# A graph layer kernel: the first layer's weights product in float16 halves, its place at source 43, and three small operations moved to GpSimd

**Trace summary.** How to read it: one execution, slowest core, us unless ns; L and a number is a source line. 1 busy time by engine, 2 the same in 40 slices (tenths; PEclk the granted TensorE clock), 3 DMA queues, 4 the chain that set the end, 5 groups by cost and what they waited for, 6 DMA issues and landing times.

```text
span 539.7 us, 18966 instructions
## 1 busy us (share of the span) xinstructions
PE 489.5 (91%) x7774; PEld 456.4 (85%) x7774; DVE 431.8 (80%) x1168; ACT 251.1 (47%) x704; POOL 152.4 (28%) x185
## 2 busy tenths in 40 slices
PE   0198997889999994999999999999999999999995
PEld 0076786778787884899999999999899999999995
DVE  4579999999999999788888778788666666666663
ACT  0177997899999994333333333333211111111111
POOL 3655776779898874000000000000000000000000
PEclk9998999999999998799999999999999999999999
DMA  3128310201111000000000000000000020011011
GB/s 71 52 65 123 52 53 14 54 14 53 34 34 41 2 3 1 2 2 3 3 2 2 2 3 1 4 2 3 1 4 2 2 41 2 2 19 26 1 27 18
DMA packets 18468, 11.41 MB, mean 21 GB/s; under 512 B 14449, under 2 KB 17025, under 8 KB 18382
## 3 DMA queue, kind: packets, MB, share of 16 engines
q1 hardware_dynamic: 17262, 7.48, 7.3%
q0 software_dynamic: 1120, 2.72, 1.9%
HBM read 6.74 MB, written 3.20 MB: 18 GB/s over the span
## 4 chain that ended last, share of the span: by engine, by line
DVE 35%; PE 33%; issue 19%; ACT 4%; SPq 2%; DMA 2%; POOL 2%; DVEq 0%; POOLq 0%
PE diff L811 26%; DVE los L558 10%; DVE mixed L594 9%; PE slab L753 3%; DVE work L682 2%; SPq L347 2%; PE diff L795 2%; DVE work L660 2%; ACT work L901 2%; DVE work L669 2%; DVE work L666 2%; DVE rdi_sc L673 1%; DVE stats L566 1%; PE diff L738 1%; DMA los<-in_dst_dram 1%
## 5 line engine op out<-in xcount | busy, mean ns | idle before, releaser
L811 PE MATMUL diff<-los,mixed 128*128 128x129 f16 x2401 | 159.9, 223 | 6.9 <-DVE los L639 6.3
L558 DVE TENSOR_TENSOR los<-mixed,iota_bank 128x6144 bf16<-128x6144 bf16 x49 | 161.3, 3340 | 0.0
L811 PEld LDWEIGHTS diff<-los,mixed 128*128 128x128 fp8e4 x2401 | 153.6, 101 | 9.0 <-issue 6.5
L811 PE MATMUL diff<-late,mixed 128*128 128x128 f16 x2401 | 150.7, 219 | 1.1 <-DVE late L685 1.1
L811 PEld LDWEIGHTS diff<-late,mixed 128*128 128x128 fp8e4 x2401 | 145.6, 99 | 2.0 <-DVE late L685 0.7
L753 PEld LDWEIGHTS slab<-hots,los 128*128 128x128 bf16 x2352 | 122.0, 100 | 22.6 <-ACT saved L849 6.8
L753 PE MATMUL slab<-hots,los 128*128 128x98 fp8e5 x2352 | 128.7, 211 | 6.3 <-DVE los L558 6.3
L840 ACT ACTIVATE hots<-diff 128x784 f16<-128x784 f32 x147 | 118.9, 851 | 11.8 <-PE diff L738 11.5
L594 DVE TENSOR_SCALAR mixed<-words 128x400 int32<-128x400 int32 x294 | 92.7, 371 | 0.0
L409 POOL TENSOR_SCALAR words<-saved 128x784 uint16<-128x784 uint16 x49 | 77.7, 1587 | 0.4
L738 PE MATMUL diff<-select,mixed 80*128 80x392 f16 x294 | 69.1, 342 | 6.7 <-DMA mixed<-rows 4.9
(11 more groups left out here) (125 smaller groups left out, 346.3 us busy)
## 6 DMA issues: line engine op xcount, KB each, us to landing
x_sb<-in_x_dram SPq DMA_DIRECT2D x4, 384.0 KB
rows_table<-rows SPq DMA_DIRECT2D x6, 252.0 KB, 2.4
mixed<-rows_table SPq DMA_DIRECT2D x18, 84.0 KB, 3.0
out_dram<-x_sb SPq DMA_DIRECT2D x8, 128.0 KB
los<-in_dst_dram SPq DMA_DIRECT2D x1, 750.0 KB
mixed<-rows SPq DMA_DIRECT2D x21, 12.0 KB, 1.8
out_dram<-x_sb SPq DMA_DIRECT2D x4, 80.0 KB
out_dram<-x_sb SPq DMA_DIRECT2D x4, 48.0 KB
```

Source lines behind the costliest of these rows:

```text
L558: nc.vector.tensor_tensor(out=los[:, b % LOS_RING].rearrange("e s (v t) -> e s v t", t=2), in0=key, in1=val, op=ALU.is_equal).then_inc(los ...
L811: ins = nc.tensor.matmul(acc[a][:, 0:width], tiles[:, a, q], parts[:, q, 0:width], start=(q == 0), stop=(q == BLOCKS - 1))
```

**Timings so far.**

| what | us |
|---|---|
| median of three runs | 538.64 |
| the profiled execution | 541.46 |
| its span in the trace | 539.7 |
| TensorE matmuls busy | 489.5 |
| TensorE weight loads busy | 456.4 |
| VectorE busy | 431.8 |
| ScalarE busy | 251.1 |
| GpSimd busy | 152.4 |

**Reference program.**

```python
def conv(x, W1, W2, src, dst):
    deg_out = clip(segment_sum(ones, src), 1.0)
    deg_in = clip(segment_sum(ones, dst), 1.0)
    norm = rsqrt(deg_out[src] * deg_in[dst])
    h_src, h_dst = x[src], x[dst]
    msg = (h_src @ W1 + h_src * h_dst @ W2) * norm[:, None]
    return x @ W1 + segment_sum(msg, dst)

h = maximum(layernorm(x), 0.0)
h = relu(conv(h, W1_1, W2_1, src, dst))
return x + conv(h, W1_2, W2_2, src, dst)
```

**Patch.** The first layer's weights are scaled and split into two float16 halves once (w0_parts). The turned pair is split likewise: ScalarE takes the high half of it, VectorE subtracts that from the accumulator for the low half, between its second and third unpacking operation. The product of the first layer is then four float16 matmuls (two halves by two parts). The scale of the weights moves from the factor of g1 to the weights, so h gets a factor that undoes it. Products are issued behind source 43 in both layers. ScalarE takes the sums of position n ahead of what it does with the product of n - 1 (except at the first position of the second layer). GpSimd takes s * h of both layers, the two small factors of a block, and the low part of g1.

```diff
...
 EARLY = 26
-LATE = 40
+LATE = 43
 
...
+    w0_parts = sb("w0_parts", [128, 2, D], FP16)
-    rdo_sc1 = sb("rdo_sc1", [128, BLOCKS], FP32)
-    rdi_sc1 = sb("rdi_sc1", [128, BLOCKS], FP32)
+    rdi_rdo = sb("rdi_rdo", [128, BLOCKS], FP32)
...
     pair = [work_f[:, (6 + 2 * i) * D:(8 + 2 * i) * D].rearrange("p (k f) -> p k f", k=2) for i in range(2)]
+    halves_t = [work[:, (10 + 2 * i) * D:(12 + 2 * i) * D].bitcast(FP16).rearrange("p (k f) -> p k f", k=2) for i in range(2)]
+    rdi_h = spread[:, 0]
+    w0_scaled = words_late[:, 1024:1024 + D]
     pair_t = [work_f[:, (10 + 2 * i) * D:(12 + 2 * i) * D] for i in range(2)]
...
 
+            def product(n):
+                b, a = n % BLOCKS, n % 2
+                pool.wait_ge(s_ready, n + 1)
+                if n >= 2:
+                    pool.wait_ge(t_ready, n - 1)
+                if n < BLOCKS:
+                    pool.wait_ge(h_ready, n + 1)
+                else:
+                    pool.wait_ge(z_used, min(n - BLOCKS + 1, BLOCKS))
+                nc.gpsimd.tensor_tensor(out=pair[a][:, 1], in0=s_sum[a], in1=h[:, b], op=ALU.mult).then_inc(product_ready, 1)
+
+            def factors(b):
+                pool.wait_ge(rdi_ready, b + 1)
+                nc.gpsimd.tensor_tensor(out=rdi_rdo[:, b:b + 1], in0=rdi[:, b:b + 1], in1=rdo[:, b:b + 1],
+                                        op=ALU.mult).then_inc(g_scale, 1)
+                nc.gpsimd.tensor_scalar(rdi_h[:, b:b + 1], rdi[:, b:b + 1], unscale1[:, 0:1], UNIT, ALU.mult,
+                                        ALU.mult).then_inc(h_scale, 1)
+
+            def low_part(b):
+                pool.wait_ge(hi1_ready, b + 1)
+                nc.gpsimd.tensor_tensor(out=parts1[:, b, D:2 * D], in0=g1[b % 2], in1=parts1[:, b, 0:D],
+                                        op=ALU.subtract).then_inc(parts1_ready, 1)
+
+            pool.wait_ge(rdo_kept, 1)
+            for n in range(POSITIONS):
+                if n == BLOCKS:
+                    low_part(n - 1)
+                product(n)
+                if n < BLOCKS:
+                    factors(n)
+                if 0 < n < BLOCKS:
+                    low_part(n - 1)
+
         @block.vector
...
                 v(nc.vector.tensor_scalar(unscale1[:], power[:], 2.0 ** -14 / UNIT, None, ALU.mult))
-
-            def unpack(n):
+                v(nc.vector.tensor_scalar(w0_scaled, wt[:, 0], scale1[:, 0:1], None, ALU.mult))
+                v(nc.vector.tensor_copy(w0_parts[:, 0], w0_scaled))
+                v(nc.vector.tensor_tensor(out=w0_parts[:, 1], in0=w0_scaled, in1=w0_parts[:, 0], op=ALU.subtract))
+
+            def unpack(n, fields=range(4)):
                 if n >= 2:
...
                     "p (q w) -> p q w", w=WORDS // 2)
-                for s in range(4):
+                for s in fields:
                     to = tile_words[:, n % 2, :, 8 * s:8 * s + 8]
...
                                                       ALU.bitwise_and)
-                ins.then_inc(tile_ready, 1)
+                if 3 in fields:
+                    ins.then_inc(tile_ready, 1)
 
...
             dve.wait_ge(deg_rooted, 1)
-            v(nc.vector.reciprocal(rdo[:], rdo[:]))
+            nc.vector.reciprocal(rdo[:], rdo[:]).then_inc(rdo_kept, 1)
+            dve.wait_ge(rdo_kept, 1)
             v(nc.vector.tensor_scalar(rdo_sc0[:], rdo[:], SC0, None, ALU.mult))
...
             dve.wait_ge(words_copied, BLOCKS)
-            nc.vector.tensor_scalar(rdo_sc1[:], rdo[:], scale1[:, 0:1], None, ALU.mult)
 
...
                     dve.wait_ge(t_ready, n - 1)
+                    dve.wait_ge(product_ready, n - 1)
                 nc.vector.scalar_tensor_tensor(s_sum[a], acc[a][:, D:2 * D], unscale, s_hi[a],
...
                                             ALU.max).then_inc(clip_ready, 1)
+                    dve.wait_ge(clip_ready, n + 1)
                 dve.wait_ge(s_ready, n + 1)
-                nc.vector.tensor_tensor(out=pair[a][:, 1], in0=s_sum[a], in1=h[:, b], op=ALU.mult)
-                if n < BLOCKS:
-                    dve.wait_ge(clip_ready, n + 1)
                 nc.vector.scalar_tensor_tensor(pair[a][:, 0], h[:, b], root[:, b:b + 1], s_sum[a],
...
                 if n < BLOCKS:
-                    v(nc.vector.reciprocal(rdi[:, b:b + 1], root[:, b:b + 1]))
-                    v(nc.vector.tensor_tensor(out=rdi_sc1[:, b:b + 1], in0=rdi[:, b:b + 1], in1=rdo_sc1[:, b:b + 1],
-                                              op=ALU.mult))
+                    nc.vector.reciprocal(rdi[:, b:b + 1], root[:, b:b + 1]).then_inc(rdi_ready, 1)
+
+            def low_turned(n):
+                a = n % 2
+                dve.wait_ge(t_hi_saved, n + 1)
+                nc.vector.tensor_tensor(out=halves_t[a][:, 1], in0=t_ps[a][:, 0:128], in1=halves_t[a][:, 0],
+                                        op=ALU.subtract).then_inc(t_lo_saved, 1)
 
...
                 if n < BLOCKS:
+                    dve.wait_ge(g_scale, n + 1)
                     if n >= 2:
-                        dve.wait_ge(hi1_ready, n - 1)
-                    nc.vector.tensor_scalar(g1[a], turn_z[a][:, 0:D], rdi_sc1[:, b:b + 1], 0.0,
+                        dve.wait_ge(parts1_ready, n - 1)
+                    nc.vector.tensor_scalar(g1[a], turn_z[a][:, 0:D], rdi_rdo[:, b:b + 1], 0.0,
                                             ALU.mult, ALU.max).then_inc(g1_ready, 1)
-                    dve.wait_ge(hi1_ready, n + 1)
-                    nc.vector.tensor_tensor(out=parts1[:, b, D:2 * D], in0=g1[a], in1=parts1[:, b, 0:D],
-                                            op=ALU.subtract).then_inc(parts1_ready, 1)
                 else:
...
                     if n + 2 < POSITIONS:
-                        unpack(n + 2)
+                        unpack(n + 2, (0, 1))
+                    if n < BLOCKS:
+                        low_turned(n)
+                    if n + 2 < POSITIONS:
+                        unpack(n + 2, (2, 3))
 
...
                 pe.wait_ge(pair_ready, n + 1)
+                pe.wait_ge(product_ready, n + 1)
                 if n >= 2:
-                    pe.wait_ge(t_saved, n - 1)
+                    pe.wait_ge(t_hi_saved, min(n - 1, BLOCKS))
+                    pe.wait_ge(t_lo_saved, min(n - 1, BLOCKS))
+                if n - 2 >= BLOCKS:
+                    pe.wait_ge(t_saved, n - 1 - BLOCKS)
                 nc.tensor.transpose(t_ps[a][:, 0:128], pair[a].rearrange("p k f -> p (k f)"),
...
                 a = n % 2
-                pe.wait_ge(t_saved, n + 1)
+                if n < BLOCKS:
+                    pe.wait_ge(t_lo_saved, n + 1)
+                else:
+                    pe.wait_ge(t_saved, n + 1 - BLOCKS)
                 if n >= 2:
...
                         pe.wait_ge(z_used, BLOCKS)
-                nc.tensor.matmul(turn_z[a][:, 0:D], pair_t[a], wt[:, n // BLOCKS], start=True,
-                                 stop=True).then_inc(z_ready, 1)
+                if n < BLOCKS:
+                    for half in range(2):
+                        for part in range(2):
+                            ins = nc.tensor.matmul(turn_z[a][:, 0:D], halves_t[a][:, half], w0_parts[:, part],
+                                                   start=(half + part == 0), stop=(half + part == 2))
+                    ins.then_inc(z_ready, 1)
+                else:
+                    nc.tensor.matmul(turn_z[a][:, 0:D], pair_t[a], wt[:, 1], start=True, stop=True).then_inc(z_ready, 1)
 
...
 
+            def save_layer(n):
+                act.wait_ge(g1_ready, n + 1)
+                nc.scalar.activation(parts1[:, n, 0:D], g1[n % 2], ACT.Copy).then_inc(hi1_ready, 1)
+                act.wait_ge(h_scale, n + 1)
+                act.wait_ge(pair_ready, n + 1)
+                act.wait_ge(product_ready, n + 1)
+                nc.scalar.activation(h[:, n], turn_z[n % 2][:, 0:D], ACT.Relu, scale=rdi_h[:, n:n + 1]).then_inc(z_used, 1)
+
             def keep_positive(n):
...
                     act.wait_ge(z_ready, n - 1)
-                nc.scalar.activation(pair_t[n % 2], t_ps[n % 2][:, 0:128], ACT.Copy).then_inc(t_saved, 1)
+                if n < BLOCKS:
+                    nc.scalar.activation(halves_t[n % 2][:, 0], t_ps[n % 2][:, 0:128], ACT.Copy).then_inc(t_hi_saved, 1)
+                else:
+                    nc.scalar.activation(pair_t[n % 2], t_ps[n % 2][:, 0:128], ACT.Copy).then_inc(t_saved, 1)
 
...
                     save_t(n - 1)
-                    if n - 1 < BLOCKS:
-                        act.wait_ge(g1_ready, n)
-                        nc.scalar.activation(parts1[:, n - 1, 0:D], g1[(n - 1) % 2], ACT.Copy).then_inc(hi1_ready, 1)
-                        nc.scalar.activation(h[:, n - 1], turn_z[(n - 1) % 2][:, 0:D], ACT.Relu,
-                                             scale=rdi[:, n - 1:n]).then_inc(z_used, 1)
+                if n == BLOCKS:
+                    save_layer(n - 1)
                 if n < POSITIONS:
...
```

(13 more changed lines are left out.)

**Forecast.** TensorE was taken to bound both layers. From 538.6 us, adding 1.6 for the layer boundary and 0.6 for the weight split, less 1.0 for half the product's possible gain, gave 539.8 us, range 536.0 to 543.0.

**Effect.** About level: a run takes 0.32% less time than it did.

The changed kernel took 536.99 us (median of 12 runs, 536.08 to 540.71) against 538.62 us before in the same runs, a ratio of 0.9968 with a 95% interval of 0.9955 to 0.9981: faster by some 1.7 us, where 1.2 us slower had been forecast. The profiled execution took 537.48 us, its span is 535.9 us. The profiled execution of the kernel before (541.46 us) lay 2.8 us above its median and was late before any line of the change had run: VectorE's large comparison behind its first look at the weights began at 52.23 us, in the kernel after at 50.22 us. So the two traces are compared stretch by stretch and not by their spans.

The account below looks back on a forecast made before the run.

Parts of the forecast that it names:

- TensorE bounds both layers: Both layers: TensorE's weight loads follow each other without a gap; VectorE, ScalarE and GpSimd matter only where TensorE waits for them.
- The four float16 matmuls cost 0.21 us, like the float32 product: First layer's product: four 128-column loads at 54 ns each, estimated 0.21 us again; gain nothing, at best 2 us over 49 blocks.
- 0.05 us of drag: First layer, seven loads behind a float32 product: some 0.05 us extra, making one product cost about 0.21 us.
- The rival named: First layer: float16 matmuls cost only their 64 streamed columns, about 0.12 us, saving 0.09 us on 49 blocks, ending near 536.4 us.
- The tile is ready just in time, 3.15 us after a stretch starts: VectorE's unpacking, second half waiting for the low half: tile ready some 3.15 us after a stretch starts, period near 3.2 us.
- The change from the first layer to the second, 1.6 us more of waiting: Layer boundary: TensorE's first wait grows about 1.3 us through GpSimd's order at position 48, the second 0.3 us.
- The split of the weights, 0.6 us: First stage, which VectorE fills: splitting the weights adds three chained VectorE operations, about 0.6 us.
- The second layer stays as it is: Second layer: no change in time expected.

**Why the prediction was wrong.**

It said 539.8 us, 1.2 us slower; the kernel became 1.7 us faster. The main cause of that outcome: a position of the first layer (one block of nodes) fell from 3.250 to 3.115 us on average, 6.3 us over 47 positions, and about 5 us of it were given back elsewhere. With the product alone put back into float32 the positions took 3.9 us more (150.3 against 146.4 us), so with the loop of VectorE and ScalarE shortened 3.9 of the 6.3 us are the product's; the other 2.4 us are the shortened loop. The two do not simply add: the float16 product alone, with the subtraction that it needs on VectorE, made the kernel 6.9 us slower.

- "TensorE bounds both layers": false for the first. TensorE was busy for 40.00 of 40.00 us by records whose matmul ends are modelled, and I took that for the bound. The chain of waits of the kernel before has only VectorE, ScalarE and issue time between 299.89 and 303.13 us; its page had DVE 35% ahead of PE 33%. In the kernel before TensorE loaded for the turn 0.04 to 0.06 us after the pair was complete, at every position between 230 and 360 us; in the changed kernel 0.19 to 0.21 us after it, at all positions but one. With float32 and the new order of the other engines a position took 3.20 us and the chain was TensorE's, so some 0.05 us of each position before was a hidden wait for the pair. The prediction gave the shortened chain no term at all.
- "The four float16 matmuls cost 0.21 us, like the float32 product": the term was mis-sized. The float32 side was near (0.23 us measured: 0.16 us, and 0.07 us more for the 32 loads behind it). The float16 side was carried over from 16-bit loads of the first stage, 54 ns each, which I took for the cost of a load; here four loads took 0.14 us, 35 ns each. Even in that stage 54 ns was not the cost of a load: near its end, in the trace of the kernel before, 48 such loads took 2.27 us, 47 ns each. What spaced the others, no run here looked for. The prediction read 0.05 us of drag out of seven loads in 0.49 us; by a plain share of 27 undisturbed loads in 1.55 us it is 0.09 us. The rival named (0.12 us and 536.4 us) had the better size.
- The Trainium skill, "TensorE: Matmul & The Clock Gate", section "Weight-path perf modes — Fast Weight Load (FWL) and DoubleRow", says that weights of 128 columns in a type other than FP32 are loaded faster, and FP32 gains nothing. The trace agrees in direction: four float16 loads in 0.14 us, two loads of the float32 product in 0.16 us and 0.07 us of drag behind them; no run here separates the loads from the columns that stream behind them.
- "The tile is ready just in time, 3.15 us after a stretch starts": no wait came of it. The chain of the changed kernel between 300 and 310 us is TensorE's, with 93.0% at the sums.
- The change from the first layer to the second, 1.6 us more of waiting: right in its mechanism, 2.1 us in size. The order of GpSimd's and ScalarE's work at position 48 is shown to be the cause of most of the first wait: with the parts of block 47 taken first there, it fell from 2.48 to 0.99 us and the kernel took 535.62 us. GpSimd's queue held the low part back by 1.3 us, as forecast (1.36 us after ScalarE's high part, 0.08 us with the order changed); ScalarE's order and GpSimd's slower subtraction came on top. The second wait grew by the 0.3 us forecast.
- The split of the weights, 0.6 us: mis-sized nearly fivefold, at 2.9 us. I counted three operations of about 0.2 us; two of them stood behind GpSimd's operations (they ended 0.05 and 0.09 us after those). With the three moved to a time when GpSimd is idle they took 0.25, 0.20 and 0.22 us, and the kernel 535.05 us.
- The Trainium skill, "SBUF — State Buffer", section "SBUF: two separate sides", states that VectorE, in an operation with two inputs in SBUF or in a two-port mode, and GpSimd share a pair of ports, held for a whole instruction by whichever starts first, while the other blocks. The trace agrees: the cast beside a 1.57 us operation of GpSimd took 1.51 us and ended with it, and 0.20 us without one.
- "The second layer stays as it is" held: from the end of TensorE's second wait at the change of layers to the last product's end the kernels took 535.54 - 382.55 = 152.99 us and 531.72 - 378.70 = 153.02 us.

The two errors on the gain (a loop not seen, a product priced too high) outweighed the two on the loss (the split and the waits at the change of layers priced too low).

**What to carry to other kernels.**

A TensorE that is busy in every slice can still wait for a loop of other engines; read the chain of waits of that very stretch, and how closely TensorE's load follows the end of what it needs (0.05 us before, 0.19 us after). When such a loop and TensorE lie within a few per cent of each other, a change to either alone can give little or lose: the float16 product alone cost 6.9 us, and gained only with the loop shortened. Where VectorE is what a stage waits for, put its small operations at a time when GpSimd is idle, and at a layer boundary order every queue by what the next layer waits for.

**What the runs showed of the hardware.**

In the kernel that splits the weights at the start of the first layer, TensorE waited 2.47 us at the change from the first layer to the second, and TensorE's granted clock behind it fell to its lower level, 1.2 GHz. Busy times by stretch (PE, PEld, DVE, ACT, POOL; then granted clock, DMA share, GB/s):

```profile
369.00:372.00 3.00, 0.67 (x14) 0.53 (x12) 1.92 (x9) 0.69 (x5) 1.17 (x4) 0.94 0.02 5
372.00:374.00 2.00, 2.00 (x20) 2.00 (x21) 0.00 (x0) 0.00 (x0) 0.00 (x0) 0.50 0.00 0
```
```profile
371.92 2.80 PEld L876 LDWEIGHTS diff<-late,mixed 128*128 128x128 fp8e4 x27 [2.47 <-issue]
```

27 loads took 2.80 us there instead of 1.55 us. The profile of the kernel with the float32 product put back shows the same fall behind its wait of 2.48 us (0.50 from 380 to 382 us); the profiled execution of the changed kernel, with the same wait of 2.48 us, kept 1.00, and so did the one whose wait fell to 0.99 us. So such a wait can cost over 1 us more than itself (2.80 against 1.55 us for the loads behind it); how often it did in the timed runs was not measured.
